# Two orders of the gating products, the prefix and one residual addition in a feed-forward block

**Trace summary.** One profiled execution on the slowest core, in us unless ns is written; L12 is line 12 of the kernel. 1 busy time (PEld: TensorE's weight loads), 2 busy tenths in 40 slices (PEclk: granted clock), 3 DMA queues, 4 the chain that ended last, 5 costly groups with the idle time before them and its releaser, 6 DMA issues. The chain is left out here.

```text
span 717.2 us, 24760 instructions
## 1 busy us (share of the span) xinstructions
PE 670.8 (94%) x10294; PEld 496.5 (69%) x10294; DVE 447.8 (62%) x1187; ACT 391.3 (55%) x691; POOL 114.5 (16%) x159
## 2 busy tenths in 40 slices
PE   3899999999999999989999999999998899799995
PEld 2567768677677776766767677677776758576764
DVE  4187776764968756668687665777756645522244
ACT  6557475644665655537566555485755366244431
POOL 8400011004001100220011003000100400505460
PEclk9999999999999999999999999999999999999998
DMA  9385352504253352122442512450525211223317
GB/s 261 67 254 134 76 140 58 153 2 106 41 139 78 103 123 87 34 74 54 126 108 75 147 61 60 105 148 14 133 66 144 96 38 57 80 86 115 104 53 241
DMA packets 86424, 72.48 MB, mean 101 GB/s; under 512 B 7558, under 2 KB 79916, under 8 KB 86188
## 3 DMA queue, kind: packets, MB, share of 16 engines
q1 hardware_dynamic: 84012, 66.10, 34.7%
q0 software_dynamic: 2304, 4.81, 2.1%
HBM read 27.88 MB, written 25.31 MB: 74 GB/s over the span
## 5 line engine op out<-in xcount | busy, mean ns | idle before, releaser
L712 ACT COPY hidden<-work 128x512 f32<-128x512 f32 x120 | 68.7, 588 | 77.2 <-PE work L1231 62.5
L773 ACT COPY q_diag<-work 64x512 f32<-64x512 f32 x128 | 74.3, 580 | 25.1 <-PE work L1239 23.9
L1239 PE MATMUL work<-xn_cur,w_qkv 128*128 128x512 f32 x160 | 82.7, 622 | 4.2 <-ACT xn_turned L738 3.0
L1231 PE MATMUL work<-w_qkv,xn_turned 128*128 128x256 f32 x256 | 73.1, 421 | 2.6 <-ACT xn_turned L706 1.3
L1159 PEld LDWEIGHTS ps_so<-p_t,vals 64*64 64x64 f32 x3072 | 49.8, 134 | 24.1 <-issue 23.1
L1486 ACT ACTIVATE hidden<-ps_h,cols 128x512 f32<-128x512 f32 x56 | 38.0, 688 | 50.6 <-PE ps_h L1683 49.1
L1290 PE MATMUL work<-w_out,att_t 128*128 128x128 f32 x512 | 64.7, 281 | 0.0
L1290 PEld LDWEIGHTS work<-w_out,att_t 128*128 128x128 f32 x512 | 60.7, 194 | 5.6 <-issue 4.5
L1231 PEld LDWEIGHTS work<-w_qkv,xn_turned 128*128 128x128 f32 x256 | 48.5, 204 | 14.6 <-issue 5.3
L1113 PEld LDWEIGHTS ps_so<-keys,q_diag 128*64 128x64 f32 x1536 | 49.4, 139 | 12.4 <-issue 9.0
L1159 PE MATMUL ps_so<-p_t,vals 64*64 64x32 f32 x3072 | 55.0, 220 | 2.6 <-ACT p_t L798 1.6
(11 more groups left out here) (269 smaller groups left out, 1161.6 us busy)
## 6 DMA issues: line engine op xcount, KB each, us to landing
vals<-hidden SPq DMA_DIRECT2D x192, 64.0 KB
sorted_values<-known_cols SPq DMA_DIRECT2D x48, 256.0 KB, 4.1
vals<-sorted_values SPq DMA_DIRECT2D x24, 512.0 KB, 4.9
vals<-hidden SPq DMA_DIRECT2D x48, 80.0 KB
disp<-keys SPq DMA_DIRECT2D x1, 2112.0 KB, 8.9
xe_all<-disp SPq DMA_DIRECT2D x8, 264.0 KB, 4.5
x_sb<-in_x_dram SPq DMA_DIRECT2D x4, 512.0 KB, 7.3
moe<-keys SPq DMA_DIRECT2D x1, 2048.0 KB, 15.1
```

The costliest lines, as they stand in the source:

```text
L712: nc.scalar.copy(dst, src).then_inc(work_act, 1)
L773: ins = nc.scalar.copy(view(q_diag, 64 * j, 64, n * 1024 + j * HALF, [[64, 2 * GROUPS], [1, HALF]]), src[64 * j:64 * j + 64, :].rearrange( ...
L1231: last = nc.tensor.matmul(w[:, h * 256:h * 256 + 256], xn_turned[:, (2 * n + h) * P:(2 * n + h) * P + P], view(w_qkv, 0, P, 2048 + c * 256 ...
L1239: nc.tensor.matmul(free_bank(step, *xt(c, n)), w_qkv[:, o:o + P], tokens[:, part * 512:part * 512 + 512], start=True, stop=True).then_inc( ...
```

**Starting point.**

| | before |
|---|---|
| median of 3 runs | 720.43 us |
| profiled execution, its own time | 718.9 us |
| its span in the profile | 717.2 us |
| TensorE matmuls busy | 670.8 us (94%) |
| VectorE busy | 447.8 us (62%) |
| ScalarE busy | 391.3 us (55%) |
| GpSimd busy | 114.5 us (16%) |
| mean granted TensorE clock | 0.985 |

**Computes.**

```python
attn_out = layer_norm(residual, attn_nw, attn_nb)
# top1_gate
logits = attn_out @ wg
gates = softmax(logits)
mask1 = one_hot(argmax(gates), E)
locations = cumsum(mask1, axis=0) - mask1            # the prefix: a token's place at its expert
mask1 = mask1 * (locations < capacity)
...
dispatched = einsum('sec,sm->ecm', dispatch, attn_out)
h = gelu(einsum('ecm,emi->eci', dispatched, inter_w) + inter_b[:, None, :])
expert_out = einsum('eci,eim->ecm', h, output_w) + output_b[:, None, :]
moe_out = einsum('sec,ecm->sm', combine, expert_out)
rh = gelu(attn_out @ res_inter_w + res_inter_b)
res_mlp_out = rh @ res_output_w + res_output_b
coef = softmax(attn_out @ res_coef)
out = res_mlp_out * coef[:, :1] + moe_out * coef[:, 1:] + residual
```

**Modification.** The first outer product whose GELU inputs were kept (`kept_outer(1)`) is cut into two halves of two row blocks, and the gating products go between them. The prefix goes in front of the last chunk of `res_inner(1)`, with `res_outer(0)` behind both. ScalarE does one GELU chunk instead of two ahead of the turned rows. VectorE does `add_residual(1)` behind the slots instead of ahead of the gating.

```diff
@@ ScalarE
-        res_gelu(0, range(2))
+        res_gelu(0, range(1))
         for n in range(2):
             act.wait_ge(t_full, n + 1)
             nc.scalar.activation(late_t[:, n * 512:n * 512 + 512], ps_t[:, n * 512:n * 512 + 512], ACT.Identity,
...
-        res_gelu(0, range(2, CH))
+        res_gelu(0, range(1, CH))
@@ VectorE
         add_residual(0)
-        add_residual(1)
         dve.wait_ge(g_full, 1)
         G.shift(link, ps_g).then_inc(shift_ready, 1)
...
         G.slots(link, yr[:, :, D + 1], c0[:, TILES - PART:]).then_inc(slots_ready, 1)
+        add_residual(1)
         link(layer_norm_rows(nc, ln_small, first_y, lambda t: x1g[:, t, :], PART, wide))
@@ TensorE
-        def outer(base, emptied, i, wb, columns):
+        def outer(base, emptied, i, wb, columns, rows=range(4)):
...
-            for j in range(4):
+            for j in rows:
...
-        def res_inner(g):
-            inner(g * CH, res_w1, known_t[:, g * 512:g * 512 + 512])
+        def res_inner(g, chunks=range(CH)):
+            inner(g * CH, res_w1, known_t[:, g * 512:g * 512 + 512], chunks)
...
-        def kept_outer(k):
+        def kept_outer(k, rows=range(4)):
             pe.wait_ge(kept_done, CH * (k + 1))
-            outer(None, k - 1, k, res_w2, lambda j: k * 512 + j * D)
+            outer(None, k - 1, k, res_w2, lambda j: k * 512 + j * D, rows)
...
-        kept_outer(1)
+        kept_outer(1, range(2))
         pe.wait_ge(t_done, 2)
         for t in range(PART):
             last = nc.tensor.matmul(ps_g[:, t * (E + 2):(t + 1) * (E + 2)], late_t[:, t * P:t * P + P], w_gate[:, :],
                                     start=True, stop=True)
         last.then_inc(g_full, 1)
-        res_inner(1)
-        res_outer(0)
+        kept_outer(1, range(2, 4))
+        res_inner(1, range(3))
         pe.wait_ge(chosen_ready, 1)
         G.prefix(ps_l).then_inc(l_full, 1)
+        res_inner(1, range(3, CH))
+        res_outer(0)
         for g in range(2, AHEAD):
```

**After the run.** The edit saved 1.3% of the run time.

| | before | after |
|---|---|---|
| median, 4 runs each on one chip | 720.78 us (719.74 to 721.69) | 712.21 us (708.45 to 712.58) |
| ratio | | 0.987, 95% interval 0.9834 to 0.9906 |
| profiled execution, its own time | 718.9 us | 712.58 us |
| its span | 717.2 us | 710.8 us |
| TensorE matmuls busy | 670.8 us | 666.1 us |

A forecast was written before the change was run, and what follows sets the result against it. Where the change acts, the prediction took a saturated TensorE with its queue in program order as the bound. Stall 4.4 plus clock 2.1 gave 6.5 us, less a little for scatters: 714.2 us, range 712.8 to 717.0.

The forecast's parts named there:

- The order of TensorE: In TensorE's queue, the prefix passes one outer product and a quarter of an inner one: 4.45 us earlier, about 603.1.
- The choice just ahead of the prefix: On VectorE, gating reductions start near 598.7 us and the chosen experts are ready near 602.2, just before the prefix.
- The feared late bank: Slower case: moved residual addition frees a bank late, holding the next outer product; with other waits about 723 us; slower 0.05.
- The stall: TensorE's wait before the first expert's columns shrinks from 4.8 to about 0.4 us, as slots and scatter come 4.4 earlier.
- the deduction: A little (about 0.3 us) taken off the 6.5 us sum for scatters that meet VectorE's displaced work.
- The clock: Behind the first expert's columns TensorE's clock stays up, returning 0.35 x 5.9 = 2.1 us; if it falls, about 716.
- The range: Whole kernel's time between 712.8 and 717.0 us; faster 0.90, same 0.05, slower 0.05.

**Why the prediction was right in its mechanism and too narrow in its range.**

The prediction summed a stall that shrinks by 4.4 us and a clock that stays up, 2.1 us, took about 0.3 us off for disturbed scatters, and forecast 714.2 us, with a range of 712.8 to 717.0; measured were 712.21 us. Its mechanism held. Two of its steps failed: the term of the stall with its deduction, which was 0.7 us too small, and the range, which put the spread between executions at nothing.

**The cause.** The change made the kernel faster because the serial chain from the prefix through slots, scatter and readback now ends before TensorE needs its rows. TensorE no longer stands still for 4.8 us at the first expert's columns, and its clock does not fall there. In the feed-forward block that is 101.89 us before and 95.03 us after, 6.86 us less; the two terms sum to 6.86 us as well. A kernel that kept the old order, but staged the first two experts from rows already in place, gained 6.92 us in the same block.

**The order of TensorE (forecast: prefix 4.45 us earlier): right.** It came 4.42 us earlier against the start of the block. The prefix had waited behind one outer product (3.57 us) and a chunk of an inner one, and passed both.

**The choice just ahead of the prefix (forecast 0.9 us ahead): right.** It was ready 0.83 us ahead. This needed the move on VectorE as well as the new order of TensorE. With TensorE's new order but the second residual addition in its old place, TensorE waited 3.11 us at the prefix and the block gained only 2.01 us (kernel ratio 0.9960, 0.9936 to 0.9984). With that addition moved alone the kernel took 719.36 us beside 719.39 us (ratio 1.0003, 0.9983 to 1.0023). The feared late bank did not matter: the moved addition's first pass ended at 607.30 us (606.61 + 0.69), and the outer product that needs its bank started at 612.33 us.

**The stall (forecast: 4.8 us down to 0.4): the term that was mis-sized.** It went to nothing. The slots came 4.41 us earlier, as forecast; the scatters then took 10.69 us from first start to last end instead of 11.23, so the rows were there about 4.9 us earlier and just before TensorE was. I had taken 0.3 us off the sum, expecting scatters to meet VectorE's displaced work and to suffer; the deduction had the wrong sign. The first scatter did suffer (1.41 us instead of 1.11), but the second gained more (0.96 us instead of 1.92). That goes with the moved addition: in the three traces with it behind the slots the eight scatters took 10.69 to 10.76 us and the longest of them 1.41 us, in the four with it ahead of the gating 11.09 to 11.24 us and 1.92 to 1.93 us. What lengthens a single scatter was not tested. Together the two are 0.7 us: 6.2 us forecast, 6.9 us found.

**The clock (forecast: stays up, 2.1 us back): right.** Behind the columns the granted clock was 0.65 over 5.9 us before and is 1.00 after, 2.06 us. Filling the stall with five unused matmuls kept the clock up while the rows came no earlier, and gave 1.85 us of the block. DMA traffic as the cause falls with the same run: about as many bytes moved behind the columns (1.47 MB against 1.49) and the matmuls ran at full speed. The mean of 0.65 is made of two levels, as short windows of the kernel before show (stretch, its us, each engine's busy us, granted clock, DMA share, GB/s):

```profile
624.00:625.00 1.00, 0.00 (x0) 0.00 (x0) 0.00 (x0) 0.00 (x0) 0.00 (x0) 0.50 0.39 84
...
629.00:630.00 1.00, 1.00 (x7) 1.00 (x6) 0.02 (x1) 0.00 (x0) 0.00 (x0) 0.50 1.03 393
...
631.00:631.50 0.50, 0.50 (x7) 0.50 (x6) 0.00 (x0) 0.00 (x0) 0.00 (x0) 1.00 0.18 68
```

The clock fell to 0.50 while TensorE stood still and was back at 1.00 from 631 us on. The Trainium skill's page "TensorE: Matmul & The Clock Gate" (Part 1) says that the gate knows only two levels, 1.2 and 2.4 GHz. The trace agrees, with 0.50 and 1.00 of full speed.

**The range (712.8 to 717.0): the step that failed.** I subtracted the sum from the median of three runs, 720.43 us, and spread the range by how unsure the sum was. What I left out is how far executions of one kernel lie apart: I put that at nothing, without a reason. The mis-sized term alone would not have left the range: 720.43 less the 6.86 us of the block is 713.57 us. The kernel before ranges from 715.96 to 722.91 us over 23 runs of one session, with a median of 719.40 us. The first comparison had four runs a side and gave 8.57 us between its medians; with 23 runs of the kernel before and 6 of the changed one it was 6.74 us, close to the 6.86 us of the block. Of the 1.83 us between these two differences, 1.38 us are the median of before (720.78, then 719.40) and 0.45 us that of after (712.21, then 712.66).

The 1.7 us by which 8.57 exceeds 6.86 do not show in the block: it took 95.03 us in both traces of the changed kernel and 94.97 us in the one without the stall (before was traced once, 101.89 us). Outside it, in seven profiled executions with the same attention code, the feed-forward block began anywhere from 583.99 to 588.95 us. That the change itself saves these 1.7 us is not borne out, since its first profiled execution entered the block 0.99 us later than before and gained 6.3 us in all; the times alone do not rule it out, since the interval of the second comparison (0.9857 to 0.9928) is 5.2 to 10.3 us. A sum of 6.9 us off the later median of 719.4 gives 712.5 us, beside 712.66 us measured.

What sets an execution's start of the block stays open. Granted clocks differ between executions of the same attention code: from 300 to 324 us it was 0.93 in two of the seven, before among them, and 1.00 in five. But these dips alone do not put the seven starts in order, and no run was made for it.

**What to carry to other kernels.**

When one instruction in a saturated in-order queue heads a long serial chain on other engines, find where the chain ends in a wait and move that head forward by at least the wait; its own inputs have to come forward too, or the wait only changes place (3.11 us at the prefix, and a gain of 2.0 instead of 6.9 us). Count a wait of TensorE with the slow clock that follows it: here 4.8 us cost 6.9, but the slow part varied (about 1.7 us behind a wait of 3.11 us, and 2.9 us behind one of 4.39 us). Forecast the difference from rows, but give the range of the time at least the spread of single executions, and compare traces from marks inside the block and not from the start of the span.

**What the runs showed of the hardware that was not expected.**

- Work that nobody needs can pay: five matmuls of 128x512 in a wait kept the granted clock at 1.00 behind it, where it had been 0.65, and made the block 1.85 us shorter though TensorE had about 4.3 us more to do. For the whole kernel the interval of the ratio just reaches 1 (0.9951 to 1.0001).
- Behind the wait of 3.11 us at the prefix the clock fell only after TensorE had work again: it was still 1.00 from 609 to 610 us, 0.50 from 612 to 613 and 1.00 again from 614 on. Over the 6.2 us that is a mean of 0.72, with the outer product at 5.20 us instead of 3.57 us in the chain of waits and DMA at a share of 0.05.
- Moving 2 us of VectorE's work to the start of the scatters made the eight scatters together shorter (10.69 to 10.76 us against 11.09 to 11.24 us), though the first of them grew.
- Single executions of one kernel on one core differed by up to 1% (715.96 to 722.91 us), and the same 712.2 to 712.7 us median hides runs from 708.45 to 714.09 us.
